# Moving relus and sums between VectorE, ScalarE and GpSimd in the last stages of a recommendation tower kernel, and moving one output product behind the last layer

## What was changed

- ACT no longer does the relu of fold (13, 1); POOL does it, as it already did for fold (14, 1). The semaphore between them goes.
- ACT sums all four blocks of (14, 0) (two before, with DVE for the other two), four of (15, 1) (three before), and two of (16, 1) (three before). DVE sums two blocks of (16, 1) and no others (before two of (14, 0), one of (15, 1), one of (16, 1)).
- On PE, the fillers ahead of the spread of stage 16 go from 5 to 3, and the 2 between the selections of chunk 3 go.
- `outputs(LAST - 1)`, with its wait, moves behind the last hidden layer's matmuls.

```diff
@@ -52,10 +52,10 @@
 
 
 
-ACT_SHARE = {(NU - 2, 0): 2, (NU - 1, 1): 3, (NU, 1): 3, (NU - 3, 1): 0, (NU - 2, 1): 0}
+ACT_SHARE = {(NU, 1): 2, (NU - 3, 1): 0, (NU - 2, 1): 0}
 FOLDS = [(NU - 3, 1), (NU - 2, 1)]
 
-DVE_SUMS = [(NU - 2, 0), (NU - 1, 1), (NU, 1)]
+DVE_SUMS = [(NU, 1)]
 ACT_SUMS = STAGES[:STAGES.index((NU - 4, 0))] + [
     (NU - 4, 0), (NU - 3, 0), (NU - 2, 0), (NU - 4, 1), (NU - 1, 0), (NU - 1, 1), (NU, 1)]
 
@@ -172,7 +172,6 @@
         act_summed = sem("act_summed")
         dve_summed = sem("dve_summed")
         pool_step = sem("pool_step")
-        relu_ready = sem("relu_ready")
         folded = sem("folded")
         fold_summed = sem("fold_summed")
         zeroed = sem("zeroed")
@@ -381,14 +380,11 @@
             for s, l in FOLDS:
                 b0 = act_share((s, l))
                 q = prod[:, s % NPR, SB * l + b0:SB * (l + 1), :, :].rearrange("q b f g -> q b (f g)")
-                if (s, l) != FOLDS[0]:
-                    pool.wait_ge(prod_ready, outer_done((s, l)))
-                    pool.tensor_scalar(q, q, bias_sb[:, l + 1:l + 2], 0.0, ALU.add, ALU.max)\
-                        .then_inc(pool_step, 1)
-                    step += 1
-                    pool.wait_ge(pool_step, step)
-                else:
-                    pool.wait_ge(relu_ready, 1)
+                pool.wait_ge(prod_ready, outer_done((s, l)))
+                pool.tensor_scalar(q, q, bias_sb[:, l + 1:l + 2], 0.0, ALU.add, ALU.max)\
+                    .then_inc(pool_step, 1)
+                step += 1
+                pool.wait_ge(pool_step, step)
                 pool.tensor_tensor(q[:, :, 0:P], q[:, :, 0:P], q[:, :, P:2 * P], ALU.add)\
                     .then_inc(pool_step, 1)
                 step += 1
@@ -445,12 +441,6 @@
                                           accum_out=sum_to(half)[:, b:b + 1])
                 if b == mine[-1]:
                     last.then_inc(act_summed, 1)
-
-            def relu_prod(half):
-                s, l = half
-                act.wait_ge(prod_ready, outer_done(half))
-                q = prod[:, s % NPR, SB * l + act_share(half):SB * (l + 1), :, :]
-                act.activation(q, q, ACT.Relu, bias=bias_sb[:, l + 1:l + 2]).then_inc(relu_ready, 1)
 
             def read_hidden1(k, half):
                 act.wait_ge(hidden1, 2 * k + half + 1)
@@ -524,7 +514,6 @@
             sum_prod((NU - 3, 0), [1, 2, 3])
             sum_prod((NU - 4, 1), [2])
             sum_y(NU - 1, 0)
-            relu_prod((NU - 3, 1))
             sum_prod((NU - 2, 0))
             sum_prod((NU - 4, 1), [3])
             sum_y(NU - 1, 1)
@@ -695,7 +684,6 @@
             spread_z(NU - 2, 1)
             spread_z(NU - 1, 0)
             outer(NU - 2, [1], 1)
-            sum_prod((NU - 2, 0))
             outer(NU - 1, [0], 0)
             spread_z(NU - 1, 1)
             outer(NU - 1, [0], 1)
@@ -703,7 +691,6 @@
             spread_z(NU)
             sum_fold((NU - 3, 1))
             outer(NU, [1])
-            sum_prod((NU - 1, 1))
             sum_prod((NU, 1))
             sum_fold((NU - 2, 1))
             dve.wait_ge(weights_in, 16 * 7)
@@ -884,7 +871,7 @@
             pe.wait_ge(u_read, NU + 1)
             for half in range(2):
                 first_hidden(LAST - 1, half)
-            keep_busy(T_bank[1][0][:, 0:P], 5)
+            keep_busy(T_bank[1][0][:, 0:P], 3)
             spread_rows(NU)
             pe.wait_ge(h1_ready, 2 * LAST)
             second_hidden(LAST - 1, 0)
@@ -892,10 +879,7 @@
             pe.wait_ge(minus_half_ready, 2)
             pe.matmul(last_psum, ones[:], b2row_sb[:], start=True, stop=False)
             select(LAST, 1)
-            keep_busy(Y[:, 1, 0:P], 2)
             select(LAST, 2)
-            pe.wait_ge(h2_dve, HC2)
-            outputs(LAST - 1)
             pe.wait_ge(h_last_in, 16)
             pe.wait_ge(h_ready, 3)
             for half in range(2):
@@ -907,6 +891,8 @@
                     pe.wait_ge(h1_dve, q - 1)
                 tile = pe.matmul(last_psum, h1_of(LAST, q), w2_sb[:, q, :], start=False, stop=q == HC1 - 1)
             tile.then_inc(hidden2, 1)
+            pe.wait_ge(h2_dve, HC2)
+            outputs(LAST - 1)
             pe.wait_ge(last_done, 1)
             pe.matmul(output_psum(LAST), y_last[:], ident_sb[:], start=True, stop=True).then_inc(output, 1)
 
```

## The computation

```
e  = stack(tbl_f[ids[:, f]])                  # 512 x 16 x 256
xk = e
for i in range(3):
    z  = einsum('bfe,bge->bfge', e, xk)       # products of all pairs of fields
    z  = relu(W_i applied over the 256 pairs + bias_i)
    z  = sum over the 256 elements            # 512 x 16, kept as an output
    xk = z broadcast over the elements        # the next layer multiplies by sums
h = concat(z_0, z_1, z_2, dense)              # 512 x 64
h = relu(h @ W_top1 + b_top1)                 # 512
h = relu(h @ W_top2 + b_top2)                 # 256
y = h @ W_top3                                # 1
```

## The kernel as it stood

| | us |
|---|---|
| median of 3 runs | 193.66 |
| lowest and highest | 193.55, 194.59 |
| profiled execution, its time | 192.97 |
| its span, first to last instruction | 191.20 |
| PE busy | 158.8 (83%) |
| DVE busy | 147.5 (77%) |
| POOL busy | 129.7 (68%) |
| ACT busy | 122.2 (64%) |
| mean granted TensorE clock, share of full | 0.955 |

### One profiled run, no edit

The page is one execution under the profiler, slowest core; times in us unless marked ns, Lnnn a source line. Parts: engine busy times, 40 slices in busy tenths (PEclk is TensorE's granted clock), DMA queues, the critical chain, the costliest instruction groups (busy, mean ns, idle before and its releaser), DMA issues.

```text
span 191.2 us, 6436 instructions
## 1 busy us (share of the span) xinstructions
PE 158.8 (83%) x2708; PEld 105.7 (55%) x2708; DVE 147.5 (77%) x145; ACT 122.2 (64%) x431; POOL 129.7 (68%) x101
## 2 busy tenths in 40 slices
PE   7678759977879696868789988788788799899894
PEld 7574336744554364545557655455553566645872
DVE  3198394829895969897989779797979498998731
ACT  2030205219295949594959788787969389989950
POOL 1777330787888786878787887777777582954910
PEclk9969757999999879999999999999999999999999
DMA  2243263130303030404030213121212200000000
GB/s 64 82 123 111 48 176 113 34 105 3 110 23 92 13 104 5 115 3 114 8 93 21 84 31 82 34 69 50 58 58 58 58 3 3 3 5 2 7 0 0
DMA packets 7846, 10.37 MB, mean 54 GB/s; under 512 B 4614, under 2 KB 5511, under 8 KB 7818
## 3 DMA queue, kind: packets, MB, share of 16 engines
q0 software_dynamic: 3072, 8.39, 15.4%
q1 hardware_dynamic: 4602, 1.58, 3.2%
q10 hardware_dynamic: 144, 0.00, 0.0%
HBM read 9.89 MB, written 0.08 MB: 52 GB/s over the span
## 4 chain that ended last, share of the span: by engine, by line
ACT 40%; PE 25%; another core or an unknown queue 15%; issue 8%; DVE 6%; DMA 2%; POOL 2%; ACTq 0%; DVEq 0%
ACT prod L444 18%; PE Y L758 11%; ACT Y L432 8%; ACT PR L413 6%; ACT XT L407 6%; PE T L731 3%; DVE PR L342 2%; DVE prod L617 2%; PE YD L743 2%; POOL X L360 2%; PE ZB L818 2%; DMA X<-in_table,idx 1%; DMA vocab_sb<-in_vocab 1%; PE T L804 1%
## 5 line engine op out<-in xcount | busy, mean ns | idle before, releaser
L342 DVE TENSOR_TENSOR PR<-T,XT 128x1024 f32<-128x1024 f32 (+6 forms) x74 | 102.4, 1432 | 9.3 <-ACT XT L407 5.1
L758 PE MATMUL Y<-PR,w_sb 128*32 128x272 f32 x1024 | 81.6, 414 | 19.9 <-DVE PR L342 10.5
L360 POOL DMA_INDIRECT X<-in_table,idx x64 | 61.6, 963 | 23.1 <-issue 15.7
L342 POOL TENSOR_TENSOR PR<-XT 128x1024 f32<-128x1024 f32 (+2 forms) x28 | 60.2, 2153 | 24.3 <-ACT XT L407 24.1
L758 PEld LDWEIGHTS Y<-PR,w_sb 128*32 128x32 f32 x1024 | 36.8, 113 | 50.1 <-issue 20.9
L444 ACT ACTIVATE prod<-prod,bias_sb 128x256 f32<-128x256 f32 x116 | 57.4, 511 | 1.0 <-DVE prod L617 0.9
L617 DVE TENSOR_TENSOR prod<-U,ZB 128x2048 f32<-128x2048 f32 (+2 forms) x18 | 34.1, 1901 | 20.5 <-remote 12.7
L432 ACT ACTIVATE Y<-Y,bias 128x136 f32<-128x136 f32 x64 | 22.0, 345 | 33.7 <-remote 30.8
L407 ACT ACTIVATE XT<-T 128x1024 f32<-128x1024 f32 (+1 forms) x18 | 16.6, 926 | 18.2 <-remote 7.5
L444 ACT ACTIVATION_READ_ACCUMULATOR prod<-prod,bias_sb 128x1 f32 x116 | 23.6, 203 | 0.0
L731 PE MATMUL T<-ident_sb,X 128*128 128x128 f32 x128 | 19.2, 291 | 3.3 <-DMA X<-in_table,idx 3.3
(11 more groups left out here) (79 smaller groups left out, 98.8 us busy)
## 6 DMA issues: line engine op xcount, KB each, us to landing
X<-in_table,idx POOLq DMA_INDIRECT x64
w_sb<-in_w SPq DMA_DIRECT2D x1, 512.0 KB
w_sb<-in_w SPq DMA_DIRECT2D x1, 226.0 KB
H<-sums_rows SPq DMA_DIRECT2D x9, 8.0 KB, 2.6
sel_sb<-in_sel SPq DMA_DIRECT2D x1, 128.0 KB
w3row_sb<-in_w3row SPq DMA_DIRECT2D x1, 128.0 KB
sums_rows<-zz SPq DMA_DIRECT2D x7, 8.0 KB, 1.4
ident_sb<-in_ident SPq DMA_DIRECT2D x1, 64.0 KB, 2.4
```

The source lines that it names most:

```text
L342: return eng.tensor_tensor(pr, x0.broadcast_to(shape), x1.broadcast_to(shape), ALU.mult)
L360: pool.indirect_dma_start(out=X[:, n % NV, g, :], out_offset=None, in_=table, in_offset=bass.IndirectOffsetOnAxis(ap=idx[:, NT * n + g:NT ...
L758: pe.matmul(Y[TR * j:TR * j + TR, h, 0:YC], w0_sb[:, c, :], PR[:, n % NPB, h, c, CB * j:CB * (j + 1), :].rearrange("q b s -> q (b s)"), st ...
```

## Expected

The end part was taken as bound by DVE with ACT just behind at stage 15, then by PE from 180.25. Terms 0.10 + 0 + 0 + 0.64 + 0 + 0 = 0.74 us gave 192.9 us, range 192.2 to 193.8.

## On the chip

Faster: a run takes 0.76% less time than it did.

| | before | after |
|---|---|---|
| median of 20 runs, us | 193.73 | 191.98 |
| ratio of the runs, 95% interval | | 0.9924 (0.990 to 0.9948) |
| profiled execution, its time and span | 192.97, 191.2 | 192.52, 190.7 |
| last full-width copy on ACT to the end of ACT's last instruction | 28.41 | 27.58 |

The kernel became faster by 0.8%, 1.5 us (1.0 to 1.9). "Faster by over 0.5%", which I gave 0.28, is what came, and not "within", which I gave 0.66. Runs over 1.5% above the fastest of their kernel are left out of the ratios, here (one of before at 203.75, two of after at 202.94 and 205.06) and in the table of experiments (among them one of e7 at 440.88, and one, three and three of the long runs of e2, e8 and e9).

What follows compares the result with a forecast made beforehand.

Steps and rivals of the forecast that it cites:

- Faster by over 0.5%: Outcome under 192.69 us: the full relief, or the forecast where bounds and noise help; chance 0.28.
- within: Outcome less than 0.5% from the time before, neither faster nor slower by more; chance 0.66.
- Steps 1 and 2: Masked sums of stage 15: DVE loses 0.92 us of work but waits for ACT, so gain 0.10 us.
- The rival of the whole relief: DVE's full 0.92 us at stage 15 comes through, gain 1.56 in all, 192.1 us; chance 0.07.
- Step 3: POOL does the first fold's relu in idle time: cost zero, both folds 0.4 us earlier.
- Step 4: Shares of (15, 1) and (16, 1): alone gain nothing, but keep ACT's sums ahead of the earlier second selection.
- the rival of the late sums: Sums or POOL's fold late for the second selection, only 0.2 us left, 193.5 us; chance 0.15.
- Step 5: Removing the fillers between chunk 3's selections on PE: gain 0.64 us, bounds 0.51 and 0.75.
- Step 6: Two fewer fillers ahead of stage 16's spread: PE's idle gap widens to about 0.8 us, gain zero.
- Step 7: Chunk 2's output product moved behind the last layer: gain zero, four records of 0.33 to 0.45 us hidden by a hair.
- The sum: All steps on the end part: 0.74 us, median 192.9 us; step bounds give 0.4 to 1.0 us.
- The rival of the clock: PE's clock falls in the end part behind the wider gap, stretching it 1.69 us to 194.6; chance 0.08.

Runs made afterwards that it cites:

- e7: The changed kernel, but DVE sums one of the four blocks of (14, 0) and ACT three; ratio to before 0.9945.
- e2: The kernel before with the three PE edits alone (five fillers to three, the two between selections gone, output product moved); ratio to before 1.000.
- e8: The kernel of e2 (before with the PE edits alone) timed once more on another chip; ratio to before 0.9968.
- e9: The kernel of e2 (before with the PE edits alone) with one filler put back between the two selections; ratio to before 0.9974.
- e3: The kernel before with the ACT, DVE and POOL edits alone, PE unchanged; ratio to before 0.9988.
- e11: The kernel before with DVE's two block sums of (14, 0) moved to ACT, the relu of fold (13, 1) left on ACT; ratio to before 1.0072.
- e12: The kernel before with only the relu of fold (13, 1) moved from ACT to POOL; ratio to before 1.0021.
- e5: The kernel before with the PE edits, but all five fillers kept ahead of the spread of stage 16; ratio to before 1.0025.
- e10: The kernel before with only the two fillers between the selections removed, the output product in its old place; ratio to before 0.9989.
- e1: The kernel before, unchanged, timed against itself; ratio 1.000 (0.9978 to 1.0022).
- e4: The changed kernel again, unchanged, against the kernel before; ratio 0.9928.
- e6: The changed kernel once more, on another chip, against the kernel before; ratio 0.9943.

## Review

### Why the prediction was right, and where it was off

**Steps 1 and 2** (0.10 us, ACT holds what DVE gives up): right. 0.08 in after, 0.10 in e3. e11 and e12 show both halves: blocks on ACT without the relu's departure delay the masked sums by 0.98, the relu's departure without the blocks gains nothing. The rival of the whole relief is refuted.

**Step 3** (POOL's relu hidden): right in cost. The timing was too hopeful: POOL began at 170.95, 0.19 behind the end of DVE's pair, and its second fold ended 21.11 behind the copy against 21.29, 0.18 earlier and not 0.4.

**Step 4** (the shares keep the sums ahead): right, and worth more than I gave it. With PE's edits alone the second selection waits for ACT; e5, e8 and e10 have tails of 27.83 to 27.85, a gain of 0.57. e3 gains 0.10. The sum is 0.67, and both together gain 0.83. The missing 0.16 is the hole on ACT that the fourth block of (15, 1) fills: ACT's six blocks, from the first start to the last read's end, last 3.21 us before (180.08 to 183.29) and 3.04 in after (180.39 to 183.43). No run has the new shares of (15, 1) and (16, 1) alone, so this part is read from the traces. I wrote that alone it gains nothing, which holds, but put no number on what the fillers' removal loses without it.

The margin was wrong as well. I had the sums end 0.4 us ahead of the second selection, and PE starts 0.26 behind ACT's last read, the distance at which it waits for that read in e5 (0.25). So the selection came in time with next to nothing left: that the rival of the late sums did not come true was a matter of hundredths.

**Step 5** (0.64 us): a little small. From the start of the first selection to that of the second it was 1.25 us (182.92 to 184.17), and is now 0.53: 0.72 less, near my upper bound of 0.75. The fillers' own distance gave the 0.64 of the forecast; the other 0.08 is that the first filler started 0.61 behind the first selection and the second selection now starts 0.53 behind it. That the filler's full-width weight load makes this difference is likely, but no run separates it. With 0.03 at the end of the second selection and 0.08 from above this makes the 0.83. The figure of 81 ns a pair that I quoted from the Trainium skill would have given 0.42 in all; the runs speak against it, for these float32 records.

**Step 6**: right in time. PE idled 0.73 us and nothing started later.

**Step 7**: right, zero. Before and after, PE's last matmul starts 0.49 us behind the start of DVE's last product; e10 against e8 gives 27.83 both times. The four records took 0.60, not 0.33 to 0.45, and just fit.

**The sum** was 0.74 for a tail that is 0.83 shorter. The parts, then, were nearly right, and the time was not. The step that failed is the one that took the tail for the whole: "I take the difference in time from the trace and subtract it from 193.66". The timed differences are 1.5, 1.4 and 1.1 us in three comparisons, with intervals whose near ends are 1.0, 0.9 and 0.7. Only the third holds 0.83. What the rest is stays open. The three profiled executions of the changed kernel agree in the tail to 0.04, the two of before to 0.01, so those executions do not hold it. But they are single ones: e2 and e8, one kernel, differ by 1.5 us there, and whether some executions of before that were not profiled have a longer tail, no trace shows.

Ahead of the tail, single executions differ by more than is sought. In the twelve profiled executions on the two later chips, which all have the same front, the copy stood anywhere from 156.96 (e10) to 158.76 us (e1), and in the first pair the front of after was even 0.38 later than that of before. Nor do these twelve hint at a shorter front: the copy stood at 158.1 on average in the four with the change's shares (e3, e4, e6, e7) and at 158.0 in the eight others. Long tails in some executions of before, a gain ahead of the tail by code that did not change, and the luck of medians would all look like this. One profile of each kernel can't tell them apart.

**The rival of the clock** came true for half of the change. With PE's edits alone it took back by time all that they gave, in e2 and e5. In the full change it hardly appears: of the 18 runs of e4 and e6 none is above 189.65. One of the 20 runs of after stands apart, 194.13 with a mean granted clock of 0.956, where the next is 192.52, and e7, whose PE order is the same, has 191.34 with 0.955. Single runs of this kind also came in e1, e3 and e11, with all fillers in place. I had it as 0.08 for the change as a whole, and did not see that it depends on the other engines' part.

### What to carry to other kernels

- When an engine is relieved, look at the wait that ends next, before the gain is counted. DVE's 0.92 us bought 0.08, because ACT's wait ended only about 0.05 us before DVE's own; e11 even lost 0.99 of tail by relieving DVE at ACT's expense.
- Two edits can be worth more together than apart. Removing fillers pulls a consumer forward, and that pays in full only if its producers are pulled forward too.
- A filler or a useful product in a wait of TensorE may be what holds the clock (none of 12 long runs in e10 against 6 of 12 in e5). Time a kernel often enough to see whether its runs fall in two groups, since one profile shows only one of them.

### What the runs showed of the hardware that I had not expected

PE's clock fell to its lower level during chunk 3's first hidden layer and stayed there in the last one, in e2, behind gaps of only 0.73 and 0.45 us; in e2's window ahead of the fall, 180 to 182, PE was busy for 1.51 of 2 us. In e8, in the same order and with the same gaps, it did not fall in the profiled execution. The tail was 29.36 with the fall and 27.83 without it, 1.5 us. Counting upper groups, it came in 7, 6 and 4 of 12 runs with the output product moved (e2, e5, e8), in 3 of 12 with one filler put back (e9), and in none of 12 where the product filled the wait (e10). Only e2's was seen in a trace; the others are inferred from the times, and in part from the runs' mean granted clock, and one such run of 12 can come in any kernel here (192.12 in e1). The step from e5's 6 to e10's none is the clear one; e9's 3 are clear of neither. Thinning the five fillers to three played no part that could be seen (e5 against e8).

Why the full change is spared, although PE runs the same instructions with the same 0.73 and 0.45 us of idle time, stays open. The differences seen are an earlier start of stage 15 by 0.1 and a second selection that follows the first in 0.53 us instead of 0.69 to 0.74. e9 put a filler in that place and still had long runs. The Trainium skill (TensorE: Matmul & The Clock Gate, section The HAM clock gate) says that the gate's window runs free of the program. That one order falls in some executions and not in others agrees with it; that it hardly does so in after is not explained by it.

POOL and DVE did not disturb one another: POOL's relu over 1024 elements took 3.70 us in each place where it ran, and DVE's products of 1024 elements 1.22 us with or without that relu beside them.
